# Last mixture of experts: half blocks of 64 rows in place of blocks of 128

### What does this kernel compute?

```python
x_flat = x.reshape(-1, 256)                       # n = 4096 rows
logits = x_flat @ router_w.T + router_b           # 32 experts
routed_idx = jnp.argmax(logits, axis=-1)
def expert_mlp(w1, b1, w2, b2):                   # 256 -> 64 -> 256
    h = jax.nn.relu(x_flat @ w1 + b1)
    return jax.nn.relu(h @ w2 + b2)
y_all = jax.vmap(expert_mlp)(weights1, bias1, weights2, bias2)
out_flat = y_all[routed_idx, jnp.arange(n)]
```

### What does the change do?

A block of the last mixture has 64 rows. There are 4,096 / 64 + 31 = 95 blocks, rounded up to 96, which fill 48 tiles of 128 rows, so there are 24 steps. Each step handles two tiles of two half blocks: four expert numbers are read, four sets of first weights copied, the first product is made for 64 columns at a time, and the two second products of a tile are accumulated in the same PSUM region. For this the input of the second product has 128 columns for each half block, of which the other half stays zero; VectorE clears them once at the start and sets the ones. The number of blocks of an expert is computed by a shift.

```diff
-                blocks = B * S * picks // P + experts - 1
-                self.N = -(-blocks // 8) * 8
+                self.rows = rows
+                blocks = B * S * picks // rows + experts - 1
+                turn = 8 * P // rows
+                self.blocks = -(-blocks // turn) * turn
+                self.N = self.blocks * rows // P
...
-                wide = self.wide[:, 0:E * NT].rearrange("p (e t) -> p e t", e=E)
-                link(dve.tensor_tensor(wide, self.run[:, :, NT - 1:NT].to_broadcast((P, E, NT)),
-                                       tiles128.unsqueeze(1).to_broadcast((P, E, NT)), ALU.is_gt))
-                link(dve.tensor_reduce(self.nblk, wide, AX.X, ALU.add))
+                link(dve.tensor_scalar(self.nblk, self.run[:, :, NT - 1], self.rows - 1.0, None, ALU.add))
+                link(dve.tensor_copy(self.nblki, self.nblk))
+                link(dve.tensor_scalar(self.nblki, self.nblki, self.rows.bit_length() - 1, None, ALU.arith_shift_right))
+                link(dve.tensor_copy(self.nblk, self.nblki))
...
+                N = self.blocks
...
+        HALF = P // 2
+        d10 = Dispatch("top", E10, 1, 8, 0, 2, 4, rows=HALF)
...
-        up12 = take(4 * 2 * UPW).rearrange("p (s n m) -> p s n m", s=4, n=2)
-        hT12 = take(4 * 2 * P).rearrange("p (s n t) -> p s n t", s=4, n=2)
+        up12 = take(4 * 4 * UPW).rearrange("p (s n m) -> p s n m", s=4, n=4)
+        hT12 = take(4 * 4 * P).rearrange("p (s n t) -> p s n t", s=4, n=4)
...
-            pool.memset(hT12[HID:HID + 1], 1.0).then_inc(ones12, 1)
-            pool.wait_ge(ones12, 1)
...
-                    down = loaded[u] = [expert_of(pe, d10, (i - 2) * 2 + n, E10 - 1) for n in range(2)]
+                    down = loaded[u] = [expert_of(pe, d10, (i - 2) * 4 + n, E10 - 1) for n in range(4)]
...
-                    for n in range(2):
+                    for n in range(4):
+                        half = slice(n % 2 * HALF, (n % 2 + 1) * HALF)
                         for k in range(KC):
-                            mm = pe.matmul(ps[0:HID, 2 + c % 2, n * P:(n + 1) * P], up12[:, c, n, k * HID:(k + 1) * HID],
-                                           g12.xT[:, c, n, k, :], start=(k == 0), stop=(k == KC - 1))
+                            mm = pe.matmul(ps[0:HID, 2 + c % 2, n * HALF:(n + 1) * HALF], up12[:, c, n, k * HID:(k + 1) * HID],
+                                           g12.xT[:, c, n // 2, k, half], start=(k == 0), stop=(k == KC - 1))
...
-                    for n in range(2):
-
-                        mm = pe.matmul(ps[:, 6 + c % 2, n * D:(n + 1) * D], hT12[0:HID + 1, c, n, :],
-                                       W_E2[0:HID + 1, bass.ds(down[n], 1), :].rearrange("p a d -> p (a d)"), start=True, stop=True)
+                    for n in range(4):
+
+                        mm = pe.matmul(ps[:, 6 + c % 2, n // 2 * D:(n // 2 + 1) * D], hT12[0:HID + 1, c, n, :],
+                                       W_E2[0:HID + 1, bass.ds(down[n], 1), :].rearrange("p a d -> p (a d)"), start=(n % 2 == 0), stop=(n % 2 == 1))
...
-                    for n in range(2):
-                        ins = act.activation(hT12[0:HID, c, n, :], ps[0:HID, 2 + c % 2, n * P:(n + 1) * P], ACT.Relu,
+                    for n in range(4):
+                        ins = act.activation(hT12[0:HID, c, n, n % 2 * HALF:(n % 2 + 1) * HALF], ps[0:HID, 2 + c % 2, n * HALF:(n + 1) * HALF], ACT.Relu,
                                              bias=up12[0:HID, c, n, KC * HID:KC * HID + 1])
...
+            dve.memset(hT12[0:HID + 1], 0.0).then_inc(ones12, 1)
+            dve.wait_ge(ones12, 1)
+            for n in range(2):
+                dve.memset(hT12[HID:HID + 1].rearrange("p s (a b) t -> p (s a) b t", b=2)[:, :, n, n * HALF:(n + 1) * HALF], 1.0).then_inc(ones12, 1)
...
-                    up = [expert_of(dve, d10, i * 2 + n, E10 - 1) for n in range(2)]
+                    up = [expert_of(dve, d10, i * 4 + n, E10 - 1) for n in range(4)]
...
-                    for n in range(2):
+                    for n in range(4):
                         ins = dve.tensor_copy(up12[:, s, n, :], W_E1[:, bass.ds(up[n], 1), :].rearrange("p a m -> p (a m)"))
```

More of the change, by code:

```diff
@@ L1326, in build, with __init__ @@
         class Dispatch:
-            def __init__(self, name, experts, picks, group, within, total, listing):
+            def __init__(self, name, experts, picks, group, within, total, listing, rows=P):
                 self.E, self.K, self.G = experts, picks, group
                 self.within, self.sums, self.listing = within, total, listing
-                blocks = B * S * picks // P + experts - 1
-                self.N = -(-blocks // 8) * 8
+                self.rows = rows
[3 more added lines that the diff above has]
+                self.N = self.blocks * rows // P
                 E, K, N = self.E, self.K, self.N
@@ L1349, in __init__ @@
                 self.lo = take(NT * K).rearrange("p (t k) -> p t k", k=K)
-                self.expert = take(N)
-                self.experti = take(N, I32)
+                self.expert = take(self.blocks)
+                self.experti = take(self.blocks, I32)
+                self.nblki = take(E, I32)
                 self.tokens = take(N, I32)
@@ L1364, in temps @@
                 E, K, N, G = self.E, self.K, self.N, self.G
-                self.wide = take(max(N * E, NT * E * (E if K > 1 else 1)))
+                self.wide = take(max(self.blocks * E, NT * E * (E if K > 1 else 1)))
                 at = free[0] - NT * E * E + max(N * E, NT * E) if K > 1 else None
@@ L1402, in dve_tables @@
                 link(dve.tensor_tensor(self.run, self.run, self.total, ALU.subtract))
-                link(dve.tensor_scalar(self.start, self.start, float(P), None, ALU.mult))
+                link(dve.tensor_scalar(self.start, self.start, float(self.rows), None, ALU.mult))
                 link(dve.tensor_tensor(self.run, self.run, self.start.unsqueeze(2).to_broadcast((P, E, NT)), ALU.add))
@@ L1874, in build @@
         E10, HID = 32, 64
-        d10 = Dispatch("top", E10, 1, 8, 0, 2, 4)
+        HALF = P // 2
+        d10 = Dispatch("top", E10, 1, 8, 0, 2, 4, rows=HALF)
         W_R10 = take(KC * E10).rearrange("p (k e) -> p k e", k=KC)
@@ L2307, in pe_experts12 @@
             loaded = {}
-            pe.wait_ge(ones12, 1)
+            pe.wait_ge(ones12, 3)
             def step(i, u, there):
@@ L2341, in act_experts12 @@
             act.sem_inc(hT12_ready, 2)
+            act.wait_ge(ones12, 1)
             def step(i, u, there):
```

### Where does the old version spend its time?

How to read it: one execution, slowest core, us unless ns; L and a number is a source line. 1 busy time by engine, 2 the same in 40 slices (tenths; PEclk the granted TensorE clock), 3 DMA queues, 4 the chain that set the end, 5 groups by cost and what they waited for, 6 DMA issues and landing times. The chain is left out here.

```text
span 1955.3 us, 28202 instructions
## 1 busy us (share of the span) xinstructions
PE 1599.4 (82%) x7982; PEld 976.1 (50%) x7983; DVE 1275.9 (65%) x2266; ACT 917.9 (47%) x1697; POOL 591.0 (30%) x637
## 2 busy tenths in 40 slices
PE   5859999999996789999975796799991699971980
PEld 3532333333332455666653454699990476751760
DVE  3748878777882247888887598466663478746332
ACT  3634777677774256666653116333320444422430
POOL 5530000000000112333222000566646777300746
PEclk9987999999999899999997799899995899985995
DMA  3442222121212000000001500355564333102685
GB/s 105 165 142 58 62 57 60 54 62 49 64 37 80 30 1 0 22 22 22 22 22 43 235 2 1 111 171 169 166 146 126 87 100 97 44 30 84 180 153 178
DMA packets 103666, 159.43 MB, mean 82 GB/s; under 512 B 17485, under 2 KB 82125, under 8 KB 102861
## 3 DMA queue, kind: packets, MB, share of 16 engines
q1 hardware_dynamic: 84366, 105.77, 16.3%
q0 software_dynamic: 19200, 52.45, 11.1%
HBM read 101.15 MB, written 56.62 MB: 81 GB/s over the span
## 5 line engine op out<-in xcount | busy, mean ns | idle before, releaser
L590 DVE TENSOR_REDUCE arena<-ps 128x2 f32<-128x1024 f32 x256 | 304.1, 1220 | 73.7 <-PE ps L414 68.5
L550 ACT ACTIVATE arena<-ps 128x512 f32<-128x512 f32 x512 | 291.3, 600 | 120.3 <-PE ps L435 112.8
L1517 POOL DMA_INDIRECT arena<-z_dram,arena x208 | 201.0, 966 | 235.9 <-DVEq L92 136.4
L435 PE MATMUL ps<-arena 99*128 99x512 bf16 x512 | 192.9, 388 | 8.9 <-ACT arena L550 3.8
L414 PE MATMUL ps<-arena 96*128 96x512 bf16 x512 | 161.5, 398 | 19.3 <-DMA arena<-split_dram 17.0
L435 PEld LDWEIGHTS ps<-arena 99*128 99x128 bf16 x512 | 49.2, 97 | 209.4 <-ACT arena L550 155.6
L1768 PE MATMUL ps<-arena 128*128 128x128 f32 x1152 | 142.0, 276 | 0.0
L1858 POOL DMA_INDIRECT arena<-y_dram,arena x128 | 128.4, 1003 | 42.9 <-issue 35.7
L445 PE MATMUL ps<-arena 128*32 128x512 f32 x1024 | 137.3, 608 | 1.1 <-ACT arena L550 1.0
L1768 PEld LDWEIGHTS ps<-arena 128*128 128x128 f32 x1152 | 136.0, 193 | 0.1
L978 PE MATMUL ps<-arena 128*128 128x256 f32 x512 | 115.6, 384 | 12.5 <-ACT arena L1078 12.5
(11 more groups left out here) (256 smaller groups left out, 3130.5 us busy)
## 6 DMA issues: line engine op xcount, KB each, us to landing
y_dram<-arena SPq DMA_DIRECT2D x104, 256.0 KB, 2.3
arena<-split_dram SPq DMA_DIRECT2D x384, 64.0 KB, 2.3
split_dram<-arena SPq DMA_DIRECT2D x8, 1536.0 KB, 5.4
z_dram<-arena SPq DMA_DIRECT2D x16, 512.0 KB, 3.0
zT_dram<-arena SPq DMA_DIRECT2D x8, 512.0 KB, 2.6
arena<-zT_dram SPq DMA_DIRECT2D x8, 512.0 KB, 7.6
arena<-in_w_gu SPq DMA_DIRECT2D x1, 4096.0 KB, 20.8
out<-arena SPq DMA_DIRECT2D x16, 256.0 KB, 2.4
```

Source lines behind the costliest of these rows:

```text
L435: pe.matmul(ps[:, 4 + c % 2, :], k6[0:QROWS, r, h, kt * P:(kt + 1) * P], q6[0:QROWS, r, h, :], start=True, stop=True).then_inc(s2_done, 1)
L550: act.activation(pT[:, kt % 2, h, :], ps[:, 4 + c % 2, :], ACT.Exp).then_inc(exp_done, 1)
L590: dve.tensor_reduce(nmax[:, qt, 2 * hp:2 * hp + 2], ps[:, 2 * hp:2 * hp + 2, :], AX.X, ALU.max, negate=True).then_inc(max_done, 1)
L1517: pool.indirect_dma_start(out=self.x[:, s, n, :], out_offset=None, in_=self.source, in_offset=bass.IndirectOffsetOnAxis(ap=self.d.tokens[: ...
```

### How long did it take before?

| what | value |
|---|---|
| median of three runs (lowest, highest) | 1963.85 us (1961.26, 1967.2) |
| the profiled execution's own time, its span | 1957.22 us, 1955.3 us |
| granted TensorE clock, mean | 0.916 |
| expert steps of the last mixture | from about 1803 to 1906 us |
| DMA share, 1840 to 1880 us and 1880 to 1900 us | 0.81 and 0.94 |
| L1517 gather on GpSimd, one, and the gap before it | 0.95 us and 0.30 us |
| L2299 GpSimd memset of the ones, once | 0.95 us |
| L1391 and L1393, routing, VectorE, one each | 1.2 us each |
| L1397 and L1399, routing, VectorE, one each | 2.3 us each |

### Did it help?

The edit cost 1.5% of the run time.

| | before | after |
|---|---|---|
| median (lowest, highest), six runs each | 1962.55 us (1954.91, 1967.2) | 1991.74 us (1987.23, 1994.6) |
| ratio after / before, 95% interval | | 1.015 (1.0132 to 1.0169) |
| profiled execution, its span | 1957.22, 1955.3 us | 1987.23, 1985.5 us |
| first to last transposes of the expert steps | 89.84 us, 31 intervals | 114.62 us, 23 intervals |

The account below looks back on a forecast made before the run. The prediction took the pipeline of steps as the bound, with TensorE and VectorE close after the change. Intervals -6, drain +3, start -1 and routing -1 made -5 us from 1963.85, so 1959.0 us, range 1949 to 1972.

Parts of the forecast that it names:

- What bounds the stage: Last mixture before the change: the pipeline of 32 steps bounds; TensorE 2.52 us a step, GpSimd the same, VectorE 2.03.
- TensorE's need after the change, 3.49 us a step: Expert steps: transposes 0.53, first products unchanged at 1.02, second products doubled to 1.94 us; 3.65 us a step allowed.
- VectorE's need, 3.37 us a step: Expert steps: rectifying copy 0.69, expert reads 2 x 0.97, weight copies 2 x 0.37 us.
- its way to a slower kernel: VectorE's reads begin with the rectifying copy: 1.66 us doubles, 4.06 us a step, about 1969 us; slower by over 0.3%: 0.23.
- the drain: End of the expert steps: three groups of second products, each 0.97 us longer, +3 us.
- the intervals: First to last transposes: 23 x 3.65 = 84 us in place of 89.8, so -6 us.
- the start: Start of the last mixture: the GpSimd memset leaves it, -1 us.
- the routing: Two operations of 2.3 us grow by half, two of 1.2 us go, lists a quarter narrower: about -1 us net.
- the late waits for gathered rows: Near the end of the steps: DMA engines get a quarter fewer bytes, so these waits should go.

### Why was the prediction wrong?

**The main cause.** The prediction was 5 us faster, and the kernel became 29 us slower. The change doubles the expert numbers that TensorE and VectorE read into registers in a step, from two to four, and these reads hold up both engines. With two reads a step on each engine and all the copies and products kept (so that half of the rows got another expert's weights), the changed kernel took 1956.55 us, 0.22% less than before (ratio 0.9978, 0.9961 to 0.9995); with four it took 1991.74 us. In the kernel before the change, two more reads a step on each engine and nothing else gave 1992.04 us against 1960.16 us. Most of it is TensorE's: with four reads on TensorE and two on VectorE the changed kernel took 1990.53 us, the other way round 1966.13 us, beside 1959.26 us for the kernel before.

**What bounds the stage.** The prediction had TensorE's pipeline as the bound, 2.52 us a step with about the same need on GpSimd and 2.03 us on VectorE. That reading was right for the kernel before.

**TensorE's need after the change, 3.49 us a step.** This was the step that failed. It summed transposes, first products (taken as unchanged) and doubled second products, and had no term for the two added reads on TensorE; their cost had been hidden before and was taken as hidden still, without being named. The sum of the work itself was right: with two reads a step it is 3.44 us. With four it is 4.54 us at full clock, because TensorE idles about 1 us before each block of transposes: from the start of the second products to the transposes it was 2.90 us on average over nine steps, and 1.83 us with two reads. Moving the reads between the second products left the step at 4.54 us.

**VectorE's need, 3.37 us a step.** Too small as well: the prediction counted the two added reads at 0.97 us together, the idle time after the rectifying copy, where the reads also run underneath that copy. The measured need is 4.03 us. The prediction named this as its way to a slower kernel: the 1.66 us doubles, which gives 4.06 us a step and about 1969 us. With four reads on VectorE alone the kernel took 1966.13 us and 4.04 us a step over the last 13 intervals, so the mechanism and the size of the step were right. That the total came so close is in part luck: the 23 intervals took 87.7 us and not 93, as the first of them were still at 3.44 us, and the drain took 8 us more than before (17.8 for 9.7) and not 3. In the changed kernel this effect lies beneath the same one on TensorE, for which the prediction had no price, neither in its sum nor among the ways to be slower.

By the Trainium skill, "DMA: Bandwidth & Descriptors", section "Latency and other measured facts", a `tensor_load` has a floor of about 600 ns. If a read of this kernel is such a load, the traces are above that floor: on VectorE two added reads cost 1.65 us (3.31 less 1.66), so 0.83 us each.

**The clock.** The prediction had 23 intervals at full clock. Of the 114.6 us between the first and the last transposes, 23 intervals of 4.54 us explain 104.4; the other 10 us go with the steps at the lower level of the clock, 1.2 in place of 2.4 GHz, at 6.46 us each. This was not foreseen. It goes with the reads on TensorE: with two reads a step on each engine the granted clock was 1.00 from 1820 to 1900 us, with the doubled products in place, and with four on VectorE alone it was 1.00 too; with four on TensorE alone it was 0.67, and in the changed kernel 0.86. With half of the second products left out and four reads kept it was 0.66 to 0.84 in the windows from 1840 to 1880 us. The mean granted clock of whole executions bears this out: 0.898 to 0.903 in the ten executions with four reads on TensorE ahead of the transposes and all products, 0.906 to 0.914 in the twenty with two.

Between the profiled executions with two and four reads a step on both engines lie 36.6 us of span: 25.6 us of slower steps (104.4 less 78.8), 10 us of clock, and 4 us of a longer drain (16.4 in place of 12.3), less 3.4 us by which the execution with four reads had begun the steps earlier.

The Trainium skill, "TensorE: Matmul & The Clock Gate", Part 1, says that the default state is throttled and activity releases it. The rise in the kernel with two reads fits that. The kernel with four reads does not at the level of the records: from 1815 to 1835 us TensorE is shown busy in all of the 20 us and the granted clock is 0.50; there the measurement decides.

**The smaller terms.** The prediction had -6 us for the intervals, +3 for the drain (from the last transposes to the first gather of the output stage), -1 for the start and -1 for the routing. In the changed kernel they measured +24.8, +6.8, -1.0 and -0.5. With two reads a step the intervals were 78.8 us for 89.8, -11, and the drain 12.3 us for 9.7, +2.6, with the same start and routing. That adds up to -10 us, but in the medians this kernel was only 3.6 us faster than before. The stage lengths come from one execution each, and this one reached the routing 3.8 us later than the kernel before (1761.15 and 1757.37 us), in code that the change does not touch; the rest is not explained.

**What stays open.** The profile has no rows for the reads, so what in a read takes the time, the load, the given range, or getting the added instructions, was not separated. Nor is it known how far a read runs beside work already queued on TensorE. With half of the second products left out, 0.97 us of work, the time from their start to the transposes fell from 2.90 us to 2.24 to 2.36 at full clock, so by 0.6 us. The reads are therefore hidden behind the products in part, neither wholly nor not at all.

It also stays open why the clock stays at its lower level for 20 us in which no pause is recorded, and why it falls with the pauses that the reads on TensorE make and not with others of about the same length. With four reads on VectorE alone TensorE paused 0.29 to 0.99 us in nearly every step, and in the kernel before it waited 0.62 to 1.37 us for gathered rows in each step from 1880 to 1899 us; the clock was 1.00 in both.

### What carries over to other kernels?

When a change splits the work into smaller pieces, count the register reads for each step and engine, not only copies and products: here a read cost about 0.8 us on VectorE, and on TensorE two more of them turned a step of 3.44 us at full clock into 4.54 us. A cost that is hidden today has no row of its own; compare it with the room that it hides in (here 0.97 us of second products, behind which two reads left no pause) before doubling it. An idle time with "issue" as its releaser on the engine that is the bound can come from its own instruction stream, and moving the instructions within that stream need not help. It is no proof: with four reads on VectorE alone TensorE's pauses had "issue" too, though they ended 0.1 us after the last weight copy. Giving each engine its added reads alone told the two apart.

### What did the runs show of the hardware?

- Register reads of expert numbers are not free on TensorE: with four ahead of the transposes it was 2.95 us from second products to transposes (2.64 to 3.29 in nine steps), with two 1.84 us, with the same products.
- On VectorE two reads took 1.66 us from the start of the copy ahead of them to the copies behind them, and four took 3.31 us.
- The granted clock stayed at 0.50 for 20 us with TensorE recorded as busy throughout, in the kernel with four reads on TensorE. With four reads on VectorE only, TensorE was busy for 71.8 of the 80 us from 1820 to 1900 us, and the clock was 1.00; in the changed kernel it was busy for 69.4 of them, and the clock was 0.86.
- First products in 16 matmuls of 64 columns took 1.07 us from start to start, eight of 128 columns 1.02 us: the doubled weight loads cost 0.05 us at most.
- With 25% fewer bytes gathered and stored, the late waits for gathered rows (steps of 3.7 us and a DMA share of 0.94 from 1880 to 1900 us before) were gone; with two reads a step in place of four the last intervals were 3.44 us, like the others.
